# A separate normalisation stage of the context dissolved into the experts before it and the attention behind it

## The edit

The norm stage is gone. Mean and variance of the rows are taken by VectorE inside the two sets of experts of layer 0, one context in front of each expert's accumulation, from a load of its own; the experts' loop is now unrolled. The reciprocal deviation and the shift of all 16 contexts are made in the norm that follows. The attention loads the raw rows once into one of two buffers. ScalarE centres and scales one tile at a time in place, one in each slot of every other group; Pool multiplies and adds the affine part, four tiles at a time; TensorE turns four tiles at a time into a PSUM bank that other work shares, and the columns are split from there instead of from a loaded copy (chunks of 500 columns and the latents' 56). The first example's rows are centred, scaled and turned ahead of the loop.

```diff
+                if of_context:
+                    dve.tensor_scalar(c_var[:], c.context_mv[:, :, :, 1], LN_EPS, None, ALU.add).then_inc(
+                        sg["context_var"], 1)
...
+                if of_context:
+                    dve.wait_ge(sg["context_std"], 1)
+                    dve.reciprocal(c.context_rstd[:], c_std[:]).then_inc(sg["context_rstd"], 1)
+                    dve.wait_ge(sg["context_rstd"], 1)
+                    dve.scalar_tensor_tensor(c.context_shift[:], c.context_mv[:, :, :, 0], -1.0, c.context_rstd[:],
+                                             ALU.mult, ALU.mult).then_inc(sg["context_shift"], 1)
...
-def stage_context_norm(c):
...
+    def own_split(n):
+
+        if n == 0:
+            return [FIRST] * (NC + 1)
+        if n == 1:
+            return [-5, -4, -1, 2, 3]
+        g0 = (2 * n - 3) * NT
+        return [g0, g0 + 1, g0 + 3, g0 + 11, g0 + 12]
+
+    def centre_at(s):
+
+        for n in range(B):
+            for t in range(SK // KT):
+                if (FIRST if n == 0 else FIRST + 1 + t if n == 1 else (2 * n - 4) * NT + t) == s:
+                    yield n, t
+
+    def turns_at(s):
+
+        for n in range(B):
+            for m in range(1, TURNS + 1):
+                if n and own_split(n)[m] - 1 == s:
+                    yield n, m
...
+    def rows_read_by(s):
+
+        done = [(NC + 1) * n + m + 1 for n in range(B) for m in range(1, TURNS + 1) if own_split(n)[m] - 1 < s]
+        return max(done)
...
+        def turned_bank(n, m):
+            return TURN_BANK + m - 1 if n == 0 else MISC_BANK
+
+        def turned_rows(n, m):
+            return ps[:, turned_bank(n, m), 0:4 * KT]
...
+                def load_own(n):
+
+                    j = n % 2
+                    if n >= 2:
+                        sp.wait_ge(sg["n_low"], NP * (n - 1))
+                        sp.wait_ge(sg["t_low"], (NC + 1) * (n - 1))
+                    sp.dma_start(rows_in[j][:, 0:SK // KT, :],
+                                 ctx_rows[n].rearrange("(t p) d -> p t d", p=KT)).then_inc(sg[f"rows_loaded_{j}"], DMA)
+                    sp.dma_start(rows_in[j][0:S, NT - 1, :], own_rows1[n]).then_inc(sg[f"own_loaded_{j}"], DMA)
+                    sp.dma_start(own_cols[j][:], own_cols1[n]).then_inc(sg[f"own_loaded_{j}"], DMA)
+                    if n >= 2:
+                        sp.wait_ge(sg["scored"], chunk_no(2 * n - 2, 0, 0))
+                    sp.dma_start(q_lo[j][:].bitcast(F32), d["qk"][n]).then_inc(sg[f"own_loaded_{j}"], DMA)
...
+                def turn_rows(n, m):
+                    pe.wait_ge(sg["normed"], TURNS * n + m)
+                    if n:
+                        if m > 1 or n == 1:
+                            pe.wait_ge(sg["t_low"], (NC + 1) * n + m)
+                        if n > 1:
+                            pe.wait_ge(sg["scaled_ready"], 2 * n - 3 + (1 if m == TURNS else 0))
+                    bank = turned_bank(n, m)
+                    for k in range(4):
+                        last = pe.transpose(ps[:, bank, k * KT:(k + 1) * KT], rows_of(n)[:, 4 * (m - 1) + k, :],
+                                            c.ident[0:KT, 0:KT])
+                    last.then_inc(sg["rows_turned"], 1)
...
+                    if own_keys:
+
+                        pe.wait_ge(sg["t_low"], rows_read_by(g * NT + 5))
...
+                    elif own_keys and m <= TURNS:
+                        act.wait_ge(sg["rows_turned"], TURNS * n + m)
+                        act.activation(ct_hi[j][:, 4 * KT * (m - 1):4 * KT * m], turned_rows(n, m), ACT.Copy).then_inc(
+                            sg["t_high"], 1)
+                    elif own_keys:
+                        act.activation(ct_hi[j][:, SK:NK], own_cols[j][:], ACT.Copy).then_inc(sg["t_high"], 1)
...
                 def split_n(n, m):
                     j = n % 2
+                    if own_keys:
+                        act.wait_ge(sg["normed"], TURNS * n + m + 1)
...
+                def centre(n, t):
+                    if t == 0:
+                        act.wait_ge(sg[f"rows_loaded_{n % 2}"], DMA * (n // 2 + 1))
+                    act.activation(rows_of(n)[:, t, :], rows_of(n)[:, t, :], ACT.Identity,
+                                   scale=c.context_rstd[:, n, t:t + 1], bias=c.context_shift[:, n, t:t + 1]).then_inc(
+                        sg["centred"], 1)
...
+                        for x in centre_at(s):
+                            centre(*x)
...
+                @block.gpsimd
+                def _(pool):
+                    link = Link(pool, sg["pool_chain"])
+                    pool.wait_ge(sg["affine"], DMA)
+                    for n in range(B):
+                        for m in range(TURNS):
+                            tiles = slice(4 * m, 4 * m + 4)
+                            rows = rows_of(n)[:, tiles, :]
+                            pool.wait_ge(sg["centred"], 4 * TURNS * n + 4 * m + 4)
+                            link(pool.tensor_tensor(rows, rows, gb[:, 0:1, :].to_broadcast([KT, 4, D]), ALU.mult))
+                            pool.tensor_tensor(rows, rows, gb[:, 1:2, :].to_broadcast([KT, 4, D]), ALU.add).then_inc(
+                                sg["normed"], 1)
 
...
+                        cols = slice(4 * KT * (m - 1), 4 * KT * m)
+                        dve.tensor_tensor(ct_lo[j][:, cols], turned_rows(n, m), ct_hi[j][:, cols].bitcast(F32),
+                                          ALU.subtract).then_inc(sg["t_low"], 1)
...
-            with run.Fori(0, E // 2 - 1) as i:
-                for j in range(2):
-                    step(i, j, True, True)
-            for j in range(2):
-                step(E // 2 - 1, j, False, j == 0)
+            for e in range(E):
+                step(e // 2, e % 2, e < E - 2, e < E - 1)
...
+                        if stats_of is not None:
+                            e = i * 2 + j
+                            sp.wait_ge(sg["stats"], e + 1)
+                            sp.dma_start(context[j][:], d["ctx"][stats_of + e + 2].rearrange(
+                                "(t p) d -> p t d", p=KT)).then_inc(sg[f"context_{j}"], DMA)
...
+                def context_stats(e):
+                    dve.wait_ge(sg[f"context_{e % 2}"], (e // 2 + 1) * DMA)
+                    if e:
+                        dve.wait_ge(sg["aggregated"], e)
+                    for t in range(SK // KT):
+                        last = dve.bn_stats(stats[:, t, :], context[e % 2][:, t, :])
+                    last.then_inc(sg["stats"], 1)
+                    dve.wait_ge(sg["stats"], e + 1)
+                    for t in range(SK // KT):
+                        last = dve.bn_aggr(c.context_mv[:, stats_of + e, t, :], stats[:, t, :])
+                    last.then_inc(sg["aggregated"], 1)
+
                 def step(i, j, two_more, one_more):
+                    if stats_of is not None:
+                        context_stats(i * 2 + j)
```

More of the change, by code:

```diff
@@ L115, in _, with stage_norm @@
             sp.wait_ge(sg["loaded"], 3 * DMA)
-def stage_norm(c, src, dst, dst_t=None, affine=None, early=()):
+def stage_norm(c, src, dst, dst_t=None, affine=None, early=(), of_context=False):
     nc, d, sg = c.nc, c.dram, c.stage("norm")
@@ L129, in stage_norm @@
         gb = sb(f"gb{c.count}", [TP, 2, D]) if affine else None
+        if of_context:
+            c_var = sb("c_var", [KT, B, SK // KT])
+            c_std = sb("c_std", [KT, B, SK // KT])
         with nc.Block() as block:
@@ L171, in _ @@
                 act.activation(std[:], var[:], ACT.Sqrt).then_inc(sg["std_ready"], 1)
+                if of_context:
+                    act.wait_ge(sg["context_var"], 1)
+                    act.activation(c_std[:], c_var[:], ACT.Sqrt).then_inc(sg["context_std"], 1)
             if dst_t is not None:
@@ L272, in _ @@
                     dve.tensor_copy(c.ybias[:], ps[0:TP, 5, 0:D]).then_inc(sg["ybias_ready"], 1)
-def stage_context_norm(c):
[L278 to L302, removed]
-                for j in range(2):
[L304 to L309, removed]
-                    for j in range(2):
[L311 to L395, removed]
-                        for q in range(4):
-                            for k in range(3):
-                                last = pe.transpose(ps[:, 4 * j + q, k * KT:(k + 1) * KT], z[:, j, 3 * q + k, :],
-                                                    c.ident[0:KT, 0:KT])
-                            last.then_inc(sg["transposed"], 1)
@@ L427, in stage_row_attention @@
     QW = R * TP
-    ctx_rows = d["ctx1"] if own_keys else d["ctx"]
-    ctx_cols = d["ctx1T"] if own_keys else d["ctxT"]
-    LOADS_N = 2 if own_keys else 1
+    ctx_rows, ctx_cols = d["ctx"], d["ctxT"]
+    own_rows1, own_cols1 = d["ctx1"][:, SK:SK + S, :], d["ctx1T"][:, :, SK:SK + S]
+    TURNS = SK // KT // 4
     def chunks_at(s):
@@ L467, in stage_row_attention @@
     FIRST, LAST_SLOT = score_start(0), GROUPS * NT + BEHIND + 6
-    def split_t_at(s):
+    def own_split(n):
```

(99 more changed lines are left out.)

## The program it belongs to

```python
def layer_norm(x, g, b):
    mu = jnp.mean(x, axis=-1, keepdims=True)
    var = jnp.var(x, axis=-1, keepdims=True)
    return (x - mu) * jax.lax.rsqrt(var + EPS) * g + b
...
# L1: x is the context (16, 1500, 128), latents are the rows of the stream (16, 56, 128)
# 16 heads of 64; keys and values of [layer_norm(x); layer_norm(latents)] (1556 rows), softmax, Wout
# L0's feed-forward, in each of 2 layers: for e in range(8):
#     out += gelu(h @ w1[e] + b1[e]) @ w2[e] + b2[e], times the router's weight
```

## Where the time went without the edit

| what | value |
|---|---|
| median of 3 runs | 3812.57 us (3809.68 to 3813.65) |
| the profiled execution | 3823.56 us, its span 3821.8 us |
| busy over the span | PE 2947.5 us (77%), DVE 2242.2 us (59%), ACT 1816.3 us (48%), POOL 754.5 us (20%) |
| 1300 to 1350 us, in the norm stage | ACT 22.73, DVE 21.16, POOL 20.54, PE 8.29 us of 50; granted clock 0.50; DMA share 0.43, 143 GB/s |
| 1100 to 1200 us, in layer 0's second set of experts | PE 97.89, ACT 35.87, DVE 12.96 us of 100; clock 0.98 |
| 1700 to 1900 us, in layer 1's attention loop | PE 196.54, DVE 161.63, ACT 145.04, POOL 0 us of 200; clock 1.00 |

### Profiler output for the unedited kernel

How to read it: one execution, slowest core, us unless ns; L and a number is a source line. 1 busy time by engine, 2 the same in 40 slices (tenths; PEclk the granted TensorE clock), 3 DMA queues, 4 the chain that set the end, 5 groups by cost and what they waited for, 6 DMA issues and landing times. The chain is left out here.

```text
span 3821.8 us, 55001 instructions
## 1 busy us (share of the span) xinstructions
PE 2947.5 (77%) x18577; PEld 2332.2 (61%) x18577; DVE 2242.2 (59%) x5943; ACT 1816.3 (48%) x3817; POOL 754.5 (20%) x503
## 2 busy tenths in 40 slices
PE   4888987878876111699999999439589999999366
PEld 1555554556555111499999998317368888888265
DVE  4565564522522442388888887351278888887665
ACT  1444443322323441477777775102267777776036
POOL 1000000200200442000000000000166666664042
PEclk9999998778778555799999999659689999999678
DMA  3434440000001443311111110002421111110066
GB/s 98 97 87 106 100 96 10 1 27 23 1 27 44 144 144 107 120 44 44 44 44 44 44 44 1 17 11 81 133 72 57 57 57 57 57 57 16 16 154 161
DMA packets 178017, 243.42 MB, mean 64 GB/s; under 512 B 16347, under 2 KB 141636, under 8 KB 177260
## 3 DMA queue, kind: packets, MB, share of 16 engines
q1 hardware_dynamic: 169580, 210.79, 19.2%
q0 software_dynamic: 8192, 29.48, 3.1%
HBM read 157.22 MB, written 40.63 MB: 52 GB/s over the span
## 5 line engine op out<-in xcount | busy, mean ns | idle before, releaser
L724 POOL TENSOR_TENSOR sb_p<-sb_side_rows,sb_mask_rows 112x500 f32<-112x500 f32 x384 | 508.5, 1363 | 1527.8 <-DMA sb_mask_rows<-mask 1352.2
L750 DVE TENSOR_TENSOR sb_pt_lo<-ps,sb_pt_hi 125x448 fp32r<-125x448 f32 x800 | 495.9, 620 | 254.7 <-ACT sb_pt_hi L683 254.2
L683 ACT ACTIVATE sb_pt_hi<-ps 125x448 fp32r<-125x448 f32 x800 | 434.5, 543 | 343.7 <-PE ps L595 342.0
L689 ACT ACTIVATE sb_p<-sb_p,sb_less_max 112x500 f32<-112x500 f32 (+1 forms) x768 | 548.3, 714 | 94.0 <-DVE sb_less_max L769 94.0
L595 PEld LDWEIGHTS ps<-sb_ident,sb_p 112*125 112x125 f32 x3200 | 464.4, 189 | 100.9 <-issue 59.5
L595 PE MATMUL ps<-sb_ident,sb_p 112*125 112x112 f32 x3200 | 476.7, 271 | 27.9 <-DVE sb_pt_lo L750 25.7
L583 PE MATMUL ps<-sb_ct_hi,sb_q_hi 128*112 128x500 f32 (+2 forms) x896 | 383.1, 428 | 60.6 <-DVE sb_ct_lo L737 39.0
L1197 DVE TENSOR_REDUCE sb_part_max<-ps 112x1 f32<-112x500 f32 x384 | 244.7, 674 | 201.5 <-PE ps L1060 199.5
L584 PE MATMUL ps<-sb_ct_hi,sb_q_lo 128*112 128x500 f32 (+2 forms) x896 | 326.5, 364 | 0.0
L585 PE MATMUL ps<-sb_ct_lo,sb_q_hi 128*112 128x500 f32 (+2 forms) x896 | 326.1, 364 | 0.0
L1133 ACT ACTIVATE sb_p<-ps 125x896 f32<-125x896 f32 x192 | 176.1, 917 | 264.1 <-PE ps L1035 263.6
(11 more groups left out here) (312 smaller groups left out, 5441.6 us busy)
## 6 DMA issues: line engine op xcount, KB each, us to landing
sb_keys<-sb_k_high SPq DMA_DIRECT2D x128, 187.5 KB, 3.8
sb_raw<-ctx SPq DMA_DIRECT2D x32, 750.0 KB
qk<-sb_qk_a SPq DMA_DIRECT2D x8, 1792.0 KB, 6.6
sb_q_lo<-qk SPq DMA_DIRECT2D x32, 448.0 KB, 3.3
sb_raw<-ctx1T SPq DMA_DIRECT2D x16, 778.0 KB, 5.8
sb_w<-f_w SPq DMA_DIRECT2D x48, 256.0 KB, 2.9
sb_ct<-ctxT SPq DMA_DIRECT2D x16, 750.0 KB, 4.5
sb_keys<-sb_k_low SPq DMA_DIRECT2D x64, 187.5 KB, 4.0
```

Source lines behind the costliest of these rows:

```text
L683: act.activation(pt_hi[b][:], ps[0:KT, TURN_BANK + s % 2, 0:QW], ACT.Copy).then_inc(sg["pt_high"], 1)
L689: act.activation(p[u][:, k0:k1], p[u][:, k0:k1], ACT.Exp, bias=less_max[:, u:u + 1], accum_out=part_sum[:, g % 2, r, j:j + 1]).then_inc(sg ...
L724: pool.tensor_tensor(p[slot_of(g, r)][:, k0:k1], side_rows[:, hp, k0:k1], mask_rows[:, k0:k1], ALU.add).then_inc(sg["biased"], 1)
L750: dve.tensor_tensor(pt_lo[b][:], ps[0:KT, TURN_BANK + s % 2, 0:QW], pt_hi[b][:].bitcast(F32), ALU.subtract).then_inc(sg["pt_low"], 1)
```

## Expected

The prediction took the norm stage to lie wholly on the path and TensorE, 98% busy, to bound the experts and attention's loop. Its sum, -271 + 6 + 52 + 20 + 8 = -185 us, gave 3627 us, between 3585 and 3680.

## Measured

Faster: a run takes 6.9% less time than it did.

The changed kernel takes 3548.71 us (median of 4 runs, 3539.32 to 3552.81) against 3811.12 us for the kernel before in the same comparison; the ratio is 0.9308, with an interval of 0.9288 to 0.9328. That is 262 us less, and more than was forecast.

The account below looks back on a forecast made before the run.

Parts of the forecast that it names:

- this step: Norm stage, from the add to the first statistics: wholly on the path, so its removal takes away 271 us.
- 86 us: Work moved elsewhere: 6 us for statistics, 52 for transposes, 20 for waits, 8 for the first example before the loop.
- 52 us "in full": Attention's loop: 192 transposes on TensorE, at the 271 ns of a similar transpose, none of it hidden.
- The 20 us of waits: Attention's loop: 20 us added for high parts coming later behind ScalarE's centrings and waits around the shared PSUM bank.
- left Pool out: Attention's loop: Pool's 96 passes, 110 us in all, spread over some 800 us ahead of use, no term in sum.
- what it feared of ScalarE: Attention's loop: with 192 centrings beside the value splits, ScalarE nears TensorE's pace, delaying high parts; within the 20 us.
- had the statistics hidden: Layer 0's experts: some 5 us of VectorE per expert should hide, as TensorE is busy 98%, VectorE 13%.
- 6 us for the first load and the end: Layer 0's experts: load in front of the first and what sticks out behind the last, 6 us for both sets.
- Forecast +8 us: Before the attention's loop: centring, affine part and turning of the first example add about 8 us.

## Review

### Why the time fell by 262 us, and where the forecast of 185 us went wrong

**The main cause.** The stage that normalised the context stood wholly on the path: 271 us, in which no engine was busy for half the time. With the stage left out and nothing in its place the kernel took 3544.75 us against 3813.53 us, 269 us less. The forecast had this step right. Since the whole change brings 262 us, the relocated work costs almost nothing in net, and here the forecast was off: it put 86 us on it. Most of that lies in the attention's loop, for which the forecast added 72 us (52 for transposes, 20 for waits); the loop became 4.9 us shorter.

**The transposes: the price was wrong.** The forecast priced 192 transposes in the attention's loop at 271 ns each, 52 us "in full", because TensorE showed 98% busy. The premise that TensorE sets the pace holds. The price does not: 271 ns is the length of a span that overlaps with its neighbours. With each of 180 turned tiles turned three times, the loop grew by 36.2 us, so one more transpose costs 101 ns. The trace could have told it before: a set of four softmax transposes at 1800.57 us was followed by the next matmul at 1800.92 us, 0.35 us for four and not 1.08. Twelve of the 192 stand ahead of the loop; at 101 ns the other 180 cost 18 us, 34 us less than forecast. The Trainium skill ("Perfetto Trace Analysis", section "Identifying the Most-Contended Engine") calls matmul busy time no good measure of how near TensorE is to its limit, because matmuls are pipelined, and recommends the weight loads' busy share beside the share of peak arithmetic. The trace agrees that there was room: the weight loads were busy for 92% of the loop before, where matmuls showed 98%.

**The 20 us of waits: wrong in sign, and the larger miss.** With the transposes at 18 us, all else in the loop took 23 us away where the forecast added 20. The forecast looked at what the new instructions could delay, and not at what else the change moves. It took the key splits out of slots 2 to 6 of every other group, where VectorE's work on them held up the spread of the inverse sums (14 waits of TensorE, 8.9 us). Moving the splits alone, in the kernel before, shortened its loop by 16.2 us and the kernel by 17 us (ratio 0.9954, 0.9938 to 0.9969). In the changed kernel, putting them back cost 15.9 us of the loop, there with waits in front of the turnings (10.3 us), each until VectorE had read the shared PSUM bank. So the freer places paid for most of the new work, first by ending the waits for the spread, then by keeping the turnings apart.

**ScalarE and Pool: nearly free.** ScalarE's share of the loop rose from 73% to 80 to 82% with 192 centrings of 485 ns (93 us), and Pool got 96 passes of 1.29 us. Without both, the loop was 4.5 us shorter, and all of that lies in its first two groups; in the 28 groups behind them it took 683.3 us without and 682.7 us with them. The forecast rightly left Pool out, and what it feared of ScalarE did not come in the steady loop.

The loop adds up thus, in us from first to last fused maximum:

| kernel | loop |
|---|---|
| before | 775.8 |
| before, splits moved | 759.6 (-16.2) |
| change without centring and affine part | 766.4 (+6.8) |
| change | 770.9 (+4.5) |

The 6.8 us are what the turnings cost in net, less than the 18 us of 180 at 101 ns. Of the 11 us between them, some 7.6 lie in the first two groups and 3.9 in the next 28. The same step also splits 500 columns at once, places the splits a little otherwise, and reads the rows from one load; which of these saves what was not measured.

**The experts.** The forecast had the statistics hidden (right: 0.1 us for the eight contexts of a set) and added 6 us for the first load and the end. It overlooked that unrolling the loop removes something: with the loop unrolled alone, a set of eight experts took 84.9 us instead of 87.2 us, 4.6 us less for both. So the term was +6 and turned out at -6.6 us, of which 4.6 us are shown and 2 us are within the scatter of what lies between the sets.

**The start of the loop.** Forecast +8 us, measured 12.8 us (113.3 us from the last accumulation to the first maximum, against 100.5 us in the kernel without the stage). 7.1 us of it went when centring and affine part were left out. The first example's rows must be centred, multiplied, shifted and turned in a chain before the first score.

With the measured sizes the sum is -272.2 + 12.8 - 6.6 - 4.9 = -270.9 us, by the traces; the medians give -262 us. The difference of 9 us is within the scatter of the traces: the last stretch alone, which the change does not touch, varies by 14 us.

### What to carry to other kernels

Price a new matmul in a stretch where TensorE is always busy by the time from one start to the next in the timeline, never by its duration: here 101 ns against 271. Before adding up what moved work costs, see what the change does to the places of the old work, and look for the short repeated waits of the bounding engine; here 14 waits of 0.6 us in a loop that showed 98% busy stood for 16 us. This stage, in which no engine was half busy, was worth its whole length once its work found room in its neighbours. What stayed was 12.8 us in front of the loop, and 5.2 us of centring and affine part in the loop's first two groups. Divide a loop into its start and its steady part before a cost is laid on either.

### What the runs showed of the hardware

A transpose of a 125 x 128 fp32 tile cost 101 ns of TensorE's time at the granted clock of 1.00 (2.4 GHz), where its span reads 269 ns; in the norm stage before, at 0.50, its span read 420 ns.

In the experts' loop, two experts to a pass, the first two of the three passes of each set took 1.1 us longer than unrolled (14.14 and 14.16 us against 13.00 us between accumulations), with a wait of TensorE of 0.96 us for ScalarE in each. A set took 87.2 us with the loop and 84.9 us unrolled.

Idle time understated what short waits of TensorE cost: moving the splits ended 10 us of its idle time and shortened the stretch by 16 us, with the same 1492 us of matmul durations in it.
